# A graph layer gathered from two fp16 parts instead of three bf16 parts, and another order of the work at the end

## The edit

The rows are kept whole in fp32, and all of a layer's rows are squared and summed: ACT squares each tile, a small product `size` on TensorE adds over the partitions, and DVE makes a power of two from the sum (`up`, and its inverse `down`). ACT then writes the first fp16 part of the rows times `up`, and DVE what is left as the second part. These can only begin when the last tile of the layer is made. POOL has no share any more. In layer 1 the order on DVE is: five second parts, the three deg copies, the other five second parts. In layer 2 the products of h0 with w22 get a bank and a DVE addition of their own (`own2`), and two of them stand ahead of the first row gather. At the end SP reads the flag and branches before it waits for the stores; tiles 5, 7 and 9 get x by an identity product on TensorE and are copied by ACT; TensorE begins its transposes after a weaker wait.

```diff
-        row_part = [region(ROWS_AT + n * T * D // 2, T * D // 2, R).bitcast(BF16)
-                    .rearrange("p (t d) -> p t d", t=T) for n in range(3)]
+        row_parts = region(ROWS_AT, T * D, R).bitcast(F16).rearrange("p (t m d) -> p t m d", t=T, m=2)
+        whole_row = region(PART_END - T * D, T * D, R).rearrange("p (t d) -> p t d", t=T)
...
         TAIL = ([("y1", 4), ("most", 0), ("norm", 0)] + [("y1", t) for t in range(5, T)]
-                + all_of("deg", len(DEGS)))
+                + all_of("deg", len(DEGS)) + [("size", 0)])
...
+            def row_sizes(layer):
+                wait_bank(pe, "size", layer)
+                pe.wait_ge(row_squared, (layer + 1) * T)
+                fill(nc.tensor.matmul(bank("size", layer)[:, 0:T], ones_f[0:R, :], row_sq[0:R, layer, :],
+                                      start=True, stop=True), "size", layer)
...
+            def own_rows(t):
+                wait_bank(pe, "own2", t)
                 pe.wait_ge(folded22, K)
                 for k in range(K):
                     at = k * N + t * R
-                    mm = nc.tensor.matmul(bank("agg2", t), h0_flat[:, at:at + P], w22[:, k, :],
-                                          start=False, stop=(k == K - 1))
+                    mm = nc.tensor.matmul(bank("own2", t), h0_flat[:, at:at + P], w22[:, k, :],
+                                          start=(k == 0), stop=(k == K - 1))
...
-                for f in range(K):
-                    gather_columns(3, f, 1)
+                for f in range(K):
+                    gather_columns(2, f, 1)
...
+            row_sizes(1)
+            for t in range(AHEAD):
+                own_rows(t)
...
                 for t in range(T):
-                    gather_rows(3, t, 1)
+                    gather_rows(2, t, 1)
+                    if t + AHEAD < T:
+                        own_rows(t + AHEAD)
...
+                if t in SUMMED_BY_PE:
+                    wait_bank(pe, "out", t)
+                    pe.wait_ge(x_back, 16 * len(ROWS_SPLIT))
+                    nc.tensor.matmul(bank("out", t)[0:R, :], ident[0:R, 0:R], xr[:, t, :], start=True, stop=False)
...
+                nc.scalar.activation(squared_row[t % 2], bank(stage, t)[0:R, :], ACT.Square, scale=norm_c[0:R, t:t + 1],
+                                     accum_out=row_sq[0:R, layer, t:t + 1]).then_inc(row_squared, 1)
...
+                    nc.scalar.activation(row_parts[:, t, 0, :], whole_row[:, t, :], ACT.Copy,
+                                         scale=up[0:R, layer:layer + 1]).then_inc(part1_ready, 1)
...
-            left_out("y1", 0)
+            whole_rows("y1", 0)
+            power_of_two(0)
+            second_parts(0, range(T // 2))
             for n, (a, w) in enumerate(DEGS):
                 wait_filled(dve, "deg", n)
                 empty(nc.vector.tensor_scalar(root_b[:, a:a + w], bank("deg", n)[:, 0:w], 1.0, None, ALU.max), "deg", n)
+            second_parts(0, range(T // 2, T))
...
-            sp.wait_ge(stored, 16 * T * len(ROWS_SPLIT))
             sp.wait_ge(flag_ready, 1)
             with sp.If(sp.value_load(flag[0:1, 0:1], min_val=0, max_val=1) != 0):
+                sp.wait_ge(stored, 16 * T * len(ROWS_SPLIT))
...
+            sp.wait_ge(stored, 16 * T * len(ROWS_SPLIT))
```

More of the change, by code:

```diff
@@ L81, in gnn_lstm_kernel @@
         END = TEMP_AT + 3 * BANK
-        assert LEFT_AT + 2 * D <= FRONT_AT and XT_AT + K * N <= W_AT and END >= W_AT + 3 * HALF
+        assert LEFT_AT + 2 + 2 * D <= FRONT_AT and XT_AT + K * N <= W_AT and END >= W_AT + 3 * HALF
         arena = sb("arena", [P, END])
@@ L96, in gnn_lstm_kernel @@
         counts = region(A_AT + T * N // 2, T * N // 2, R).bitcast(I16).rearrange("p (t n) -> p t n", t=T)
-        adj = [region(A_AT + n * T * N // 2, T * N // 2, R).bitcast(BF16).rearrange("p (t n) -> p t n", t=T)
+        adj = [region(A_AT + n * T * N // 2, T * N // 2, R).bitcast(F16).rearrange("p (t n) -> p t n", t=T)
                for n in range(2)]
-        adj_flat = region(A_AT, T * N + 2, R).bitcast(BF16)
-        row_part = [region(ROWS_AT + n * T * D // 2, T * D // 2, R).bitcast(BF16)
-                    .rearrange("p (t d) -> p t d", t=T) for n in range(3)]
-        left = [region(LEFT_AT + n * D, D, R) for n in range(2)]
+        adj_flat = region(A_AT, T * N + 2, R).bitcast(F16)
+        row_parts = region(ROWS_AT, T * D, R).bitcast(F16).rearrange("p (t m d) -> p t m d", t=T, m=2)
+        whole_row = region(PART_END - T * D, T * D, R).rearrange("p (t d) -> p t d", t=T)
+        past_adj = region(LEFT_AT, 2, R)
+        squared_row = [region(LEFT_AT + 2 + n * D, D, R) for n in range(2)]
         colA = region(COLS_AT, K * N).rearrange("p (k n) -> p k n", k=K)
@@ L214, in gnn_lstm_kernel @@
         norm_c = sb("norm_c", [P, T])
+        norm_sum = sb("norm_sum", [P, T])
+        norm_own = sb("norm_own", [P, T])
+        row_sq = sb("row_sq", [P, 2, T])
+        rows_sq = sb("rows_sq", [P, 2])
+        half_exp = sb("half_exp", [P, 2], I32)
+        up = sb("up", [P, 2])
+        down = sb("down", [P, 2])
         bias_r = sb("bias_r", [3 * K + G, P])
@@ L244, in gnn_lstm_kernel @@
         many_ready = sem("many_ready")
+        row_squared = sem("row_squared")
+        scale_step = sem("scale_step")
+        scale_known = sem("scale_known")
         part1_ready = sem("part1_ready")
         part2_ready = sem("part2_ready")
-        part3_ready = sem("part3_ready")
         filled = [sem(f"filled{b}") for b in range(BANKS)]
@@ L361, in gnn_lstm_kernel @@
         for product in TAIL:
[L362 to L365, removed]
+            put(product, next(later) if product[0] in ("y1", "size") or product[1] > 0 else spare)
+        AHEAD = 2
+        LAST_STAGES = all_of("own2", AHEAD)
+        for t in range(T):
+            LAST_STAGES += [("agg2", t)] + [("own2", t + AHEAD)] * (t + AHEAD < T) + [("x2T", t - 1)] * (t > 0)
+        Z_FROM = len(LAST_STAGES)
         LAST_STAGES += all_of("z", X_LATE) + [("x2T", T - 1)] + all_of("z", G * B)[X_LATE:]
         later = itertools.cycle(range(BANKS))
-        for product in all_of("agg1", K * B) + all_of("y2", T):
+        for product in all_of("agg1", K * B) + all_of("y2", T) + [("size", 1)]:
             put(product, next(later))
-        later = itertools.cycle((4, 5, 6, 7, 0, 1, 2, 3))
-        assert (len(LAST_STAGES) + 4) % BANKS == 0
+        later = itertools.cycle([(n - len(LAST_STAGES)) % BANKS for n in range(BANKS)])
         for product in LAST_STAGES + all_of("out", T) + all_of("again", T):
@@ L478, in is_laid @@
             return laid_by_act(n) or laid_by_pe(n)
+        SUMMED_BY_PE = (5, 7, 9)
         def span_of(i):
@@ L507, in _ @@
             wait_first(sp, "y2", T)
-            sp.wait_ge(part3_ready, 2 * T)
+            sp.wait_ge(part2_ready, 2 * T)
             for j in range(K):
@@ L591, in _ @@
                 begin = end
[L593 to L596, removed]
             def unit(n, s, sw, i, k):
@@ L736, in _ @@
                     through("y1", i, h0T, w11)
+                elif stage == "size":
+                    row_sizes(0)
                 elif stage == "deg":
@@ L761, in gather_columns @@
                 for s in range(T):
-                    pe.wait_ge(part3_ready, s + 1)
                     for m in range(parts):
+                        if m == 0:
+                            pe.wait_ge(part1_ready, s + 1)
+                        elif m == counted_:
+                            pe.wait_ge(part2_ready, s + 1)
                         for n, (a, w) in enumerate(NBLK):
                             nc.tensor.matmul(bank("agg1", f * B + n)[:, 0:w],
-                                             row_part[m // counted_][:, s, f * P:(f + 1) * P],
+                                             row_parts[:, s, m // counted_, f * P:(f + 1) * P],
                                              adj[m % counted_][:, s, a:a + w], start=(s == 0 and m == 0), stop=False)
@@ L780, in gather_rows @@
                 for s in range(T):
-                    pe.wait_ge(part3_ready, T + s + 1)
                     for m in range(parts):
+                        if m == 0:
+                            pe.wait_ge(part1_ready, T + s + 1)
+                        elif m == counted_:
+                            pe.wait_ge(part2_ready, T + s + 1)
                         at = ((m % counted_) * T + s) * N + t * R
-                        nc.tensor.matmul(bank("agg2", t), adj_flat[:, at:at + P], row_part[m // counted_][:, s, :],
-                                         start=(s == 0 and m == 0), stop=False)
+                        mm = nc.tensor.matmul(bank("agg2", t), adj_flat[:, at:at + P], row_parts[:, s, m // counted_, :],
+                                              start=(s == 0 and m == 0), stop=(s == T - 1 and m == parts - 1))
+                fill(mm, "agg2", t)
+            def own_rows(t):
+                wait_bank(pe, "own2", t)
                 pe.wait_ge(folded22, K)
```

(136 more changed lines are left out.)

## What the kernel has to compute

```python
def _gcn2_layer(h, h0, src, dst, norm, w1, w2, b, layer):
    beta = float(np.log(LAMBDA / layer + 1.0))
    x = h * norm
    agg = jax.ops.segment_sum(x[src], dst, num_segments=h.shape[0])
    agg = agg * norm
    f = agg * (1.0 - ALPHA)
    f0 = h0 * ALPHA
    rst = (1.0 - beta) * f + beta * (f @ w1) + (1.0 - beta) * f0 + beta * (f0 @ w2) + b
    return jax.nn.relu(rst)

def _L0_gnn_ref(feat, ...):
    h = feat @ fc_w.T + fc_b
    norm = jnp.clip(deg, 1.0, None) ** (-0.5)
    res = _gcn2_layer(h, h, src, dst, norm, w1_1, w2_1, b_1, layer=1)
    return _gcn2_layer(res, h, src, dst, norm, w1_2, w2_2, b_2, layer=2)

x = x + _L0_gnn_ref(_layernorm(x, axis=-1), src, dst, ...)
x = x + _L0_ffn_ref(_layernorm(x, axis=-1)[None], ...)[0]   # the LSTM: sigmoid and tanh gates, a scan over the rows
```

## The kernel as it stood

| what | us |
|---|---|
| median of three runs | 919.13 |
| the profiled execution's own time | 919.6 |
| span of its trace | 917.7 |
| PE busy | 870.9 (95%) |
| DVE, ACT, POOL busy | 559.1, 484.7, 296.3 |
| share of PE in the chain that ended last | 86% |
| SP's last wait, for the stores to land | 3.6 |
| issue of the 20 stores by SP | 902.72 to 912.87 |
| the flag's last instruction on DVE | 910.54 to 910.95 |
| products of the gathers, bf16 (L765, L784) | 64.5 and 66.4 |

### One profiled run, no edit

The page is one execution under the profiler, slowest core; times in us unless marked ns, Lnnn a source line. Parts: engine busy times, 40 slices in busy tenths (PEclk is TensorE's granted clock), DMA queues, the critical chain, the costliest instruction groups (busy, mean ns, idle before and its releaser), DMA issues.

```text
span 917.7 us, 14169 instructions
## 1 busy us (share of the span) xinstructions
PE 870.9 (95%) x4502; PEld 504.7 (55%) x4502; DVE 559.1 (61%) x1030; ACT 484.7 (53%) x974; POOL 296.3 (32%) x462
## 2 busy tenths in 40 slices
PE   3799899999999999999999999999999999999993
PEld 1344534455544444445455466666666777566672
DVE  5976874740011233232333269999999566999986
ACT  7633534200013100004655469999999454888793
POOL 3422303100003100000221136666666333566662
PEclk9999999999999999999999999999999999999997
DMA  9000001000000601001111049000000000000003
GB/s 287 16 1 1 0 1 58 2 1 1 1 0 1 195 25 32 23 23 34 46 46 47 11 196 360 5 1 1 1 2 1 1 2 1 1 2 1 1 1 113
DMA packets 18737, 35.42 MB, mean 39 GB/s; under 512 B 1427, under 2 KB 9807, under 8 KB 18290
## 3 DMA queue, kind: packets, MB, share of 16 engines
q1 hardware_dynamic: 18671, 34.55, 11.5%
HBM read 19.18 MB, written 15.36 MB: 38 GB/s over the span
## 4 chain that ended last, share of the span: by engine, by line
PE 86%; DVE 6%; ACT 3%; issue 2%; POOL 1%; DMA 0%; SPq 0%; DVEq 0%; POOLq 0%
PE ps L864 33%; PE ps L832 15%; PE ps L651 8%; PE ps L784 7%; PE ps L765 7%; PE ps L666 4%; PE ps L789 4%; PE ps L702 4%; PE ps L772 4%; DVE arena L1349 2%; DVE arena L1199 1%; DVE arena L1198 1%; ACT arena L936 1%; ACT arena L1068 1%; ACT arena L929 1%
## 5 line engine op out<-in xcount | busy, mean ns | idle before, releaser
L864 PE MATMUL ps<-arena 128*128 128x313 f16 (+1 forms) x2560 | 350.5, 296 | 2.6 <-ACT ps L1088 1.8
L864 PEld LDWEIGHTS ps<-arena 128*128 128x128 f16 x2560 | 240.0, 97 | 113.1 <-ACT ps L1088 19.7
L604 POOL TENSOR_TENSOR arena<-arena 128x313 f32<-128x313 f32 (+1 forms) x160 | 121.2, 758 | 349.4 <-ACT arena L1070 255.0
L1068 ACT ACTIVATE arena<-arena 128x939 f32<-128x939 f32 (+1 forms) x160 | 157.6, 985 | 69.7 <-DVE arena L1349 52.9
L1349 DVE SCALAR_TENSOR_TENSOR arena<-ps,arena 128x936 f32<-128x936 f32 (+3 forms) x144 | 169.4, 1176 | 30.7 <-PE ps L864 30.6
L1363 DVE TENSOR_TENSOR_SCAN arena<-arena 128x313 f32<-128x313 f32 (+1 forms) x160 | 166.7, 1042 | 7.2 <-POOL arena L604 7.1
L832 PE MATMUL ps<-arena 128*128 128x512 f32 (+1 forms) x384 | 134.6, 512 | 0.0
L832 PEld LDWEIGHTS ps<-arena 128*128 128x128 f32 x384 | 72.3, 189 | 61.3 <-issue 61.1
L1198 DVE TENSOR_SCALAR arena<-arena 125x500 bf16<-125x500 int16 x208 | 71.8, 345 | 26.5 <-PE ps L702 24.2
L1092 ACT ACTIVATE arena<-arena 128x313 f32<-128x313 f32 (+1 forms) x160 | 73.6, 460 | 9.6 <-DVE arena L1363 4.4
L624 POOL TENSOR_TENSOR arena<-arena 128x313 f16<-128x313 f32 (+1 forms) x96 | 71.0, 740 | 8.9 <-DVE arena L1312 8.7
(11 more groups left out here) (164 smaller groups left out, 808.6 us busy)
## 6 DMA issues: line engine op xcount, KB each, us to landing
zx_kept<-arena SPq DMA_DIRECT2D x1, 10000.0 KB, 27.0
arena<-in_L_gnn_w SPq DMA_DIRECT2D x4, 1024.0 KB, 12.1
arena<-in_x SPq DMA_DIRECT2D x5, 448.0 KB
x_kept<-arena SPq DMA_DIRECT2D x10, 224.0 KB
arena<-x_kept SPq DMA_DIRECT2D x1, 2240.0 KB
out<-arena SPq DMA_DIRECT2D x10, 224.0 KB
arena<-in_L_ffn_W_f SPq DMA_DIRECT2D x8, 256.0 KB, 2.9
arena<-in_L_ffn_W_i SPq DMA_DIRECT2D x8, 256.0 KB, 3.1
```

The source lines that it names most:

```text
L604: nc.gpsimd.tensor_tensor(g[:, 1, :], g[:, 1, :], g[:, 3, :], ALU.mult).then_inc(ig_ready, 1)
L864: mm = nc.tensor.matmul(ps[:, 4 * (n % 2) + q, 0:w], w_part[part][:, k, q, j * P:(j + 1) * P], oper[sw.source][:, k, a:a + w], start=(part ...
L1068: nc.scalar.activation(g[:, 0:3, :], z[:, 0:3, :], ACT.Sigmoid).then_inc(unit_gated, 1)
```

## Timing with the edit

Change in run time: -3.8%.

The changed kernel takes 885.11 us, the median of four runs (884.06 to 887.41), beside 919.66 us of the kernel before measured with it: ratio 0.9622, 95% interval 0.959 to 0.9654. The profiled execution took 884.06 us, its span is 881.9 us.

A forecast was written before the change was run, and what follows sets the result against it. The prediction took PE to bound the kernel where the change acts, with both gathers on the chain without a gap. Gains of 13.7 + 20.5 + 1.0 = 35.2 us gave 884.0 us, range 879 to 889.5.

The forecast's parts named there:

- the end term: End of the kernel: twenty stores' issue sets the pace as before; the branch, taken while they land, gives about 1 us.
- The gathers lose a third of their products: Both layers' gathers: two parts instead of three save 5.32 us a column block, 2.16 a row tile, so 21.3 and 21.6 us.
- The first gather starts late, behind the deg copies: Layer 1: bank 0 is emptied only after five second parts, so the gather starts near 174.5 instead of 168.54, 6.0 us lost.
- The lower clock behind the gap: Layer 1's gather: after PE stands still, it begins at the lower clock level, taken to cost 1.6 us.
- Layer 1 in sum: Layer 1: 21.3 us from the shorter gather less 7.6 us given back, a gain of 13.7 us.
- Layer 2: Layer 2: 21.6 us less 1.1 for last square and size, own products covering most else; gain 20.5 us.
- The strongest way to end slower: Layer 1's first gather: lower clock throughout adds 76 us, kernel takes 960 us; chance of any slower outcome 0.02.

## Afterwards

### Why the prediction was right, but for the size of the end term

The forecast was 884.0 us in a range of 879 to 889.5; 885.1 was measured. Point by point:

**The gathers lose a third of their products (forecast 21.3 + 21.6 us).** This is the main cause of the outcome, and it is shown from both sides. With a third pass put back into the changed kernel and nothing else, it took 928.9 us, ratio 1.0109 to the kernel before. With the third pass taken from the kernel before and nothing else, it took 875.7 us, ratio 0.9524. In the chain a column block fell from 15.97 to 10.65 us and a row tile from 6.48 to 4.32. It worked in full because PE carried both gathers without a gap, so that each product less was time less.

**The first gather starts late, behind the deg copies (forecast 174.5 us, 6.0 us lost).** It started at 174.21 us and waited 6.33 us for these copies. Counted from the first deg product it started after 8.7 us instead of 3.2, so the late start cost 5.5 us; the forecast's own terms, 168.3 + 0.8 + 5 x 0.72 + 1.58, also give 174.3 and not 174.5. The parts were ready from 169 us on; what PE lacked was PSUM bank 0, which holds deg 2 and is emptied by DVE only after five second parts of 0.68 us each. In the profile this is only a wait for DVE; the order in which banks are handed out tells why a copy of 0.5 us holds up the gather.

**The lower clock behind the gap (forecast 1.6 us).** PE stood still for 6.3 us; the granted clock was 0.70 in that stretch, 0.61 in the first 3.8 us of the gather and 1.00 from 178 us on. The 60 products took 12.27 us instead of 10.65, so 1.62. With fp32 products laid into the gap so that PE kept busy, the clock stayed at 1.00 and they took 10.65. The fall of the clock was forecast from the end of the kernel before; its price of 1.6 us had no working behind it, so that it fits to the tenth is luck. The Trainium skill, "TensorE: Matmul & The Clock Gate", section "What's actually happening", says that idling throttles the array from 2.4 to 1.2 GHz and activity releases it; by that rule both stretches of the trace come out as they did.

**Layer 1 in sum (forecast 13.7 us).** Measured 14.2 with y2 and deg; the start that cost 5.5 us instead of 6.0 makes up the difference. What could have spoiled the estimate, and has no term in the forecast, was a second chain under the first: ten second parts, the scaling of h0 (5.8 us) and the folding of the weight w21 (0.9 us) on DVE. The fold of w21 ended at 184.0 us and PE asked for it at 186.5, so 2.5 us were in hand. With the deg copies moved ahead of all second parts the gap was 4.0 us shorter, but a wait of 0.88 us for w21 appeared and only 2.7 us were gained. So of the 7.1 us that the first block lost to its late start and the clock, the order of the copies can give back less than half; behind that stands DVE's own work, which the change put later: h0's scaling came at 169.15 us before and comes at 177.37 after.

**Layer 2 (forecast 20.5 us, of which 1.1 lost).** Measured 20.2. From the end of y2 at 287.14 us to the first own product at 288.45 PE lost 1.3 us. The two own products (h0 with its folded weight, 3.44 us each), which stand ahead of the first row gather, covered the power of two and most of the parts: the gather follows them, 6.97 us in all, without a gap, and the granted clock stayed at 1.00 from 288 to 296 us.

**The end (forecast 1 us).** This is the term that was mis-sized: 15.0 us from the first store to the end became 12.6, 2.3 less. The issue of the stores is no shorter (10.15 us before, 10.30 after). The gain lies between the last store's issue and the end, 4.8 us before and 2.3 after. With the wait for the stores put back ahead of the branch this stretch was 3.8 us, so by one trace of each the branch is worth 1.4 of the 2.5 us, although the times (885.7 beside 885.1) can't show it. The other 1.1 us were not isolated, and part of them at least is scatter: the kernel before with two passes, whose end is as it was, had 4.0 us there and 12.9 us from the first store to the end. The three tiles by identity product and ACT are worth nothing that can be measured (884.5 us without them): DVE's ten additions and the flag are done before SP, at about 0.5 us a store, has issued the last of the 20.

**What the forecast didn't have.** From the gate products to the first store the changed kernel takes 485.17 us and the one before 484.41, 0.8 us less. All five variants of the changed kernel have 485.1, the kernel before with two passes 484.4. Most of this arises at two places in the sweeps, whose code is the same. There DVE stands idle although it waits for nothing that the profile shows (`issue`), 0.64 of the 0.76 us together, and some 3 us behind each the chain on PE, which is in one piece in the kernel before, breaks off (555.8 and 624.8 us):

```profile
552.95 1.14 DVE L1433 SCALAR_TENSOR_TENSOR arena<-ps,arena 128x939 f32<-128x939 f32 x1 [0.31 <-issue]
...
621.94 1.14 DVE L1433 SCALAR_TENSOR_TENSOR arena<-ps,arena 128x939 f32<-128x939 f32 x1 [0.33 <-issue]
```

The same two pauses stand in the traces of all five variants of the changed kernel, and in neither trace of the kernel before, with three passes or with two. No run here isolated what makes DVE pause, and it stays open.

The strongest way to end slower, a lower clock through the whole first gather, did not come: it lasted until 178 us.

### What to carry to other kernels

Where a trace shows one engine without a gap, products taken from it are worth their full time, so count them first; then look for what the new form can only begin later, and who holds the bank or buffer that the first product needs, as it may be a copy that has nothing to do with the new data. Before an order is mended, follow the second chain: here 4.0 us less of gap gave 2.7, since DVE's folding ended only 2.5 us before PE needed it. A quantity of the whole (a sum over all tiles) costs a stop of the pipeline once per layer, and independent products laid into it, as the own products here, cover it at 1.3 us where layer 1 pays 5.5 for the late start and 1.6 for the clock.

### What the runs showed of the hardware

- A gap of 2.33 us on PE, with a few short products before it, already went with granted clocks of 0.76 and 0.81 in the next two stretches of 4 us (the kernel with the deg copies first); the kernel before had 1.00 after a wait of 0.96 us, and the kernel with PE kept busy 1.00 throughout.
- An fp32 product of 512 columns stands in the trace as two records and takes 0.87 us, four times the 0.216 us of an fp16 one.
- fp16 and bf16 products go at the same rate: 10.65 us for 60 of either kind.
- The issue of the same 20 stores by SP took 8.9 to 10.5 us in the eight traces. From the last issue to the end it was 2.1 to 3.2 us in the five with SP's branch ahead of its wait for the stores, and 3.8 to 4.8 us in the three with the wait first.
- DVE can pause for about 0.3 us with no wait shown: 0.31 and 0.33 us at two places of the sweeps in the changed kernel, the same two in its five variants, and none there in the kernel before.
